# Two-layer graph attention and label convolution on one core: the second layer's attention weights scaled by GpSimd in place of VectorE

### What is the reference?

```python
h = maximum(layernorm(x), 0)
# GAT layer 1: 4 heads of 128; GAT layer 2: 1 head of 256
def gat_layer(x, mask, W, a_src, a_dst, bias, concat):
    xl = (x @ W).reshape(B, N, H, F)
    e = leaky_relu(asrc[:, :, None] + adst[:, None], 0.2)   # asrc, adst: xl times a_src, a_dst
    attn = softmax(where(mask, e, -1e9), axis=1)
    out = einsum('bsdh,bshf->bdhf', attn, xl)               # then concat or mean of heads, + bias
mask = (adj > 0) | eye(N)
x = x + gat_layer(elu(gat_layer(h, mask, W1, ...)), mask, W2, ...)
h = maximum(layernorm(x), 0)
x = x + h + einsum('bni,doi->bno', h, weights) + take(bias, adj).sum(2)
```

### Which lines change?

`normalise2` is taken out of VectorE's list, where it stood between `elu_max` and `low_rows1`, and put into GpSimd's list ahead of `normalise1`. GpSimd multiplies by the reciprocal as a second tensor, spread over the 128 columns, where VectorE took it as a scalar per partition. The waits are the same two: for the reciprocal (`s_rsum2`), and for TensorE to have read the buffer two graphs ago (`s_P2T`). The lag is 3 in GpSimd's list and was 4 in VectorE's, since GpSimd's slot `t` runs beside TensorE's slot `t` with `normalise1` at lag 0 and VectorE's `recip1` at lag 1; in both lists P2 of a graph comes right after the reciprocals of the same slot.

```diff
+            def normalise2(g, p):
+                pool.wait_ge(s_rsum2, g + 1)
+                if after(g, 2):
+                    pool.wait_ge(s_P2T, g - 1)
+                pool.tensor_tensor(P2[p][:, :], L2[p][:, :], rsum2[p][:, :].broadcast_to([128, 128]),
+                                   ALU.mult).then_inc(s_P2, 1)
...
             pipeline(pool, [(add_bias2, 2), (low_h, -2), (inverse_std2, 4), (inverse_std1, -3), (mask_off_diagonal, -2), (low_h2, 5),
-                            (normalise1, 0), (split_h1, 1), (low_w1, -3), (low_w2, 0)])
+                            (normalise2, 3), (normalise1, 0), (split_h1, 1), (low_w1, -3), (low_w2, 0)])
...
-            def normalise2(g, p):
-                dve.wait_ge(s_rsum2, g + 1)
-                if after(g, 2):
-                    dve.wait_ge(s_P2T, g - 1)
-                dve.tensor_scalar(P2[p][:, :], L2[p][:, :], rsum2[p][:, :], None, ALU.mult).then_inc(s_P2, 1)
...
-                           (elu_max, 2), (normalise2, 4), (low_rows1, -1), (release1, -4), (layer_norm1, -2), (leaky1, 0),
+                           (elu_max, 2), (low_rows1, -1), (release1, -4), (layer_norm1, -2), (leaky1, 0),
```

### Where does the old version spend its time?

How to read it: one execution, slowest core, us unless ns; L and a number is a source line. 1 busy time by engine, 2 the same in 40 slices (tenths; PEclk the granted TensorE clock), 3 DMA queues, 4 the chain that set the end, 5 groups by cost and what they waited for, 6 DMA issues and landing times.

```text
span 513.4 us, 15065 instructions
## 1 busy us (share of the span) xinstructions
PE 484.8 (94%) x3428; PEld 418.7 (82%) x3428; DVE 460.9 (90%) x1821; ACT 439.9 (86%) x1604; POOL 387.2 (75%) x556
## 2 busy tenths in 40 slices
PE   4498999999999999999999999999999999999875
PEld 1377898898888888888888888888888889888754
DVE  7878989999999999999999999999999999998763
ACT  2378999999999999999999999999999999988841
POOL 3266887888888878887887878887887888887641
PEclk9999999999999999999999999999999999999996
DMA  8100111111110111111110111111111111000011
GB/s 224 54 32 3 34 34 52 55 45 43 52 52 21 52 52 52 52 32 52 52 46 27 52 52 52 32 52 52 42 32 51 52 52 52 2 24 23 21 42 42
DMA packets 29149, 23.73 MB, mean 46 GB/s; under 512 B 1976, under 2 KB 28860, under 8 KB 29120
## 3 DMA queue, kind: packets, MB, share of 16 engines
q1 hardware_dynamic: 27328, 21.44, 13.6%
q10 hardware_dynamic: 1792, 1.98, 1.6%
HBM read 14.56 MB, written 8.39 MB: 45 GB/s over the span
## 4 chain that ended last, share of the span: by engine, by line
PE 86%; issue 4%; ACT 3%; DVE 2%; POOL 2%; ACTq 1%; DMA 0%; DVEq 0%; POOLq 0%
PE pA L914 10%; PE pY L926 6%; PE pY L927 6%; PE pY L928 6%; PE pX L888 6%; PE pX L887 6%; PE pX L889 6%; PE pC L951 5%; PE pA L907 5%; PE pH L868 4%; PE pH L959 3%; PE pF L970 3%; PE pF L972 3%; PE pF L971 3%; PE pZ L896 3%
## 5 line engine op out<-in xcount | busy, mean ns | idle before, releaser
L449 ACT ACTIVATE L<-L,nmax 128x128 f32<-128x128 f32 x256 | 101.1, 432 | 0.0
L332 POOL TENSOR_TENSOR h_lo<-h,h_hi 128x512 fp32r<-128x512 f32 x64 | 84.1, 1314 | 20.4 <-ACT h_hi L503 19.8
L355 POOL TENSOR_TENSOR hT_lo<-hT_f,hT_hi 128x256 fp32r<-128x256 f32 x64 | 47.4, 740 | 52.8 <-ACT hT_hi L432 52.7
L926 PE MATMUL pY<-w_hi,h_hi 128*128 128x258 f32 x256 | 76.4, 298 | 1.3 <-POOL h_lo L332 1.2
L927 PE MATMUL pY<-w_lo,h_hi 128*128 128x258 f32 x256 | 72.7, 284 | 0.0
L928 PE MATMUL pY<-w_hi,h_lo 128*128 128x258 f32 x256 | 72.4, 283 | 0.0
L348 POOL TENSOR_TENSOR P<-L,rsum 128x512 f32<-128x512 f32 x64 | 66.5, 1039 | 5.6 <-DVE rsum L741 5.6
L914 PE MATMUL pA<-PT,xl 128*128 128x128 f32 x512 | 67.5, 275 | 0.5 <-ACT PT L457 0.5
L914 PEld LDWEIGHTS pA<-PT,xl 128*128 128x128 f32 x512 | 63.0, 192 | 0.7 <-ACT PT L457 0.7
L735 DVE CUSTOM_DVE_ANT_0 L<-pZ,L 128x128 f32<-128x128 f32 x256 | 58.5, 281 | 1.0 <-ACT L L444 0.9
L449 ACT ACTIVATION_READ_ACCUMULATOR L<-L,nmax 128x1 f32 x256 | 59.1, 231 | 0.0
(11 more groups left out here) (156 smaller groups left out, 1688.5 us busy)
## 6 DMA issues: line engine op xcount, KB each, us to landing
x_all<-in_x SPq DMA_DIRECT2D x32, 256.0 KB, 2.8
out<-x_all SPq DMA_DIRECT2D x32, 256.0 KB, 2.2
adj_all<-in_adj SPq DMA_DIRECT2D x32, 128.0 KB, 2.6
x_all<-in_L_gnn_W ACTq DMA_DIRECT2D x2, 512.0 KB, 5.5
rhs<-lhs SPq DMA_DIRECT2D x64, 6.0 KB
rhs<-lhs SPq DMA_DIRECT2D x64, 1.0 KB
x_all<-in_L_gnn_weights ACTq DMA_DIRECT2D x2, 256.0 KB, 8.3
x_all<-in_L_gnn_att_src ACTq DMA_DIRECT2D x1, 128.0 KB, 6.0
```

The lines of the kernel that those rows point to most:

```text
L332: pool.tensor_tensor(h1_lo[p][:, :, :].rearrange("p a b -> p (a b)"), h1[p][:, :], h1_hi[p][:, :, :].rearrange("p a b -> p (a b)").bitcast ...
L449: last = act.activation(L1[p][:, h, :], L1[p][:, h, :], ACT.Exp, bias=nmax1[p][:, h:h + 1], scale=-1.0, accum_out=sum1[p][:, h:h + 1])
L926: pe.matmul(pY[:, 0:C2], h1_hi[p][:, k, :], w2_hi[:, k, :], start=(k == 0), stop=False)
```

### What were the times without the change?

| | us |
|---|---|
| median of 3 runs | 515.46 (514.21 to 515.85) |
| profiled execution | 515.12, of which the span is 513.4 |
| PE busy | 484.8 (94%) |
| DVE busy | 460.9 (90%) |
| ACT busy | 439.9 (86%) |
| POOL busy | 387.2 (75%) |

### Did it help?

Faster: a run takes 1.7% less time than it did.

| | before | after |
|---|---|---|
| median of 3 runs, us | 515.46 (514.21 to 515.85) | 506.38 (506.33 to 506.76) |
| profiled execution, us | 515.12 | 506.33 |
| span, us | 513.4 | 504.6 |
| ratio of the times | 1 | 0.9831 (0.9804 to 0.9859) |

The account below looks back on a forecast made before the run. TensorE's slots were taken to bound the kernel. Slots -8.35, start -0.3 and end +0.4 gave -8.2 us, taken as -8.1 for rough edges: 515.1 to 507.0 us, 80% range 505.0 to 511.5.

Parts of the forecast that it names:

- Both excesses: TensorE slots longer than the short 7.145 us: 0.17 and 0.41 us, together 0.58 us per four graphs.
- -8.35 us in the slots: 56 slots (turns through TensorE's steps) all fall to 7.145 us from 408.47 us in total, saving 8.35 us.
- -0.3 us at the start: The slot before 62.11 us has the same late `hn`; some 0.3 us more gained.
- +0.4 us at the end: In the last slots P2's scaling is on the chain; GpSimd makes each of two slots 0.2 us later.
- 0.40 us for GpSimd's operation: Duration of P2's scaling on GpSimd, estimated at 403 ns, taken as 0.40 us, between bounds 191 and 755 ns.
- `hn` at about 1.65 us into the slot: VectorE's layer 1 norm, ready by about 1.65 us, while TensorE asks for it at 2.69.
- What the 0.40 costs: GpSimd's added work ahead of P1's scaling and `split_h1` costs nothing, up to about 0.70 us.
- the 0.34 us stand before L868: TensorE's wait before transposing `hn` in a short slot, reckoned to swallow a further 0.34 us of P1's lateness.
- The price of 0.94 us: Duration of GpSimd's P2 scaling from which the kernel was forecast to be slower than before.
- The floor of 7.145 us from ScalarE's chain: Shortest slot, 7.145 us: TensorE's `hn` transposes wait for ScalarE to read the same PSUM bank, untouched by the change.
- All four: Rivals: one excess stays, 0.11; nothing changes, 0.07; slower by the hold, 0.05; slower by GpSimd, 0.04.
- the fourth, P1 made late by GpSimd: Rival: GpSimd's narrow product costs nearly as much as the wide; at 1.04 us, 520.9 us; chance 0.04.

Follow-up runs that it names:

- the halves: Kernel before the change, VectorE still scaling P2, but GpSimd scaling P1 in two halves of two heads: 508.8 us, ratio 0.9876.
- the unheld operation: Changed kernel plus a spare statistics instruction over 128 constant columns on VectorE where it had scaled P2: 507.5 us, ratio 0.9851.
- the repeat: Changed kernel measured once more, with nothing altered: 506.7 us, ratio 0.9843 to the kernel before.
- the reordered kernel: Changed kernel with TensorE's P2 and layer 2 norm transposes between the projection's halves and ScalarE's mask instruction later: 498.1 us, ratio 0.9673.

### Why was the prediction right, point by point?

- *The cause.* "Both excesses thus begin with L780 being held behind L348": shown by the halves (excess gone with VectorE's work unchanged) and by the unheld operation (work back, no excess).
- *-8.35 us in the slots.* It was 7.75. All slots but the first of them fell to 7.145; the first stayed at 7.65 (7.60 before), where 7.15 was reckoned. The half microsecond is that one slot. TensorE waits for P1 in it, and it takes 7.29 us without the scaling, 7.65 with it and 8.02 with it twice: in this one slot of the 56 GpSimd's piece costs its full 0.36 us from start to start. The prediction had reckoned it like the others.
- *-0.3 us at the start.* 0.93. The slot that the forecast named, the one before the first row, took 6.67 us before and 6.32 after: 0.35 less, as put. Another 0.53 us lie ahead of the fourth slot, and these are TensorE's clock by all that the traces show. In the first slot of the kernel (from 22.75 us before, 23.20 after) the matmuls go at the slower of two paces, 0.43 us from start to start where the same matmuls go at 0.23 us later; so TensorE isn't at full speed there, though the page's row of the clock has a 9 for every slice but the last. The full level is recorded from 26.7 us on in the kernel before and from 24.9 in the changed one. The fast pace comes with it, and work that the change doesn't touch is done sooner. The last projection matmul of that slot and the eight matmuls that sum the weights of layer 2, before and after:

```profile
24.89 0.63 PE L889 MATMUL pX<-w_hi,hT_lo 128*128 128x512 f32 x1
...
25.74 2.37 PE L855 MATMUL pY<-x_all,minus_ones 128*128 128x256 f32 x8
```

```profile
25.16 0.39 PE L890 MATMUL pX<-w_hi,hT_lo 128*128 128x512 f32 x1
...
25.61 1.89 PE L856 MATMUL pY<-x_all,minus_ones 128*128 128x256 f32 x8
```

That it isn't the change's doing, the other runs show. Over the twelve traces the full level comes between 24.4 and 27.9 us, and the fourth slot starts between 41.9 and 43.7 us, the later the later the level came, to within 0.2 us. The earliest, 24.4 and 41.9, is the run with P2 on VectorE by the operation with two inputs, whose first row stood at 61.27 us, as early as in the changed kernel; the latest, 27.9 and 43.7, is the one with no scaling. No run set the clock on purpose, so what it is worth is read off these traces: about half a microsecond of the gain of 8.8 us in span. It makes up the later start of the run with the spare statistics, too (the fourth slot at 43.7 us in place of 42.3), but not that of the run with the halves (42.5).
- *+0.4 us at the end.* 0.11 less than before in the first trace and 0.12 more in the repeat. That the step is on the chain there is right (0.42 us of the wait go when it isn't done at all); that GpSimd does it later than VectorE by something that shows isn't.
- *0.40 us for GpSimd's operation*, from the product four times as wide and the one-column operation: 397 ns.
- *`hn` at about 1.65 us into the slot*: 1.25 to 1.55. Asked for at 0.37: 0.44 to 0.46.
- *The sum.* That 507.0 was so near is in part luck: the slots gave 0.6 us less than forecast, the end 0.5 us more and the start 0.6 us more, most of that by the clock, which the forecast didn't have. The mechanism doesn't hang on that.
- *What the 0.40 costs.* Nothing in the 55 full slots, as put. The limit beside it, "anything up to about 0.70 costs nothing", was near the mark, by a working with a wrong step: "the 0.34 us stand before L868 would swallow a further 0.34". By that step a late P1 had more room than a late `h1_lo`, which gave the 0.70. The runs show P1 to be the nearer limit, since only 0.13 us can be swallowed: 0.52 + 0.13 = 0.65, and 0.72 from start to start cost 0.07 us a slot. The price of 0.94 us for the point from which the kernel is slower was too high, too, as it had nothing for the first slot and a fixed 0.4 us for the end. In whole kernels, 0.72 us in place of 0.36 cost 4.1 to 4.3 us and 1.06 cost 15.5 us, 1.3 and 1.7 us of that at the start. On a straight line between these two the gain is used up at some 0.86 us, which is an estimate.
- *The floor of 7.145 us from ScalarE's chain.* Right as to what sets it, as the reordered kernel shows, in which ScalarE reads the shared bank sooner; its worth was 0.15 us a slot (7.147 to 6.996, without the first).
- *The rivals.* All four are excluded by the slots; of the fourth, P1 made late by GpSimd, the first slot shows 0.36 us. The rule of the Trainium skill that offloading between these two might not help (Perfetto Trace Analysis, section "Optimizing Scalar/DVE Operations") is borne out by the holds, which are still there (`hn`, 918 ns), and not by the time: what is held now is an instruction that has a microsecond to spare.

### What carries over to other kernels?

An instruction whose duration swings between 0.28 and 1.1 us on the same shape, as here, is probably being held; look at what the other engine does in just that time, and then at what stands behind the held one, since a hold costs only what is urgent behind it. Here moving the work, or cutting the instruction that holds it in two, did the same in the loop. A part of a kernel that the change doesn't touch can still differ between two traces; compare the clock there before you count it as a gain. An idle stretch before a weight load isn't the array's idle time: take the distance from matmul to matmul, with the wait and without it, before you count it as a gain or as slack.

### What did the runs show of the hardware?

- Two forms of VectorE operations on SBUF alone, product with a per-partition scalar and product followed by a minimum with a second tensor, ended 0.1 to 0.15 us after GpSimd's running instruction (1.10 and 1.16 us where 0.28 and 0.35 are the shortest). A statistics operation on SBUF, beside GpSimd's two scalings, was not held in any of its 64 times (0.27 to 0.29 us).
- A held operation gets through between two GpSimd instructions that stand back to back, and at the first such place: after the first half of P1's scaling, 0.68 us in place of 1.09.
- The GpSimd instruction at whose start a held one gets through is itself a little longer. With P2 scaled twice, P1's scaling took 1.08 to 1.10 us in the 28 slots in which `hn` got through at its start, and 1.03 to 1.05 us in the others.
- The two levels of TensorE's clock show in the distance of like matmuls: 0.43 and 0.23 us for 512 columns in the first slots, and for `convolve` at the end, 1.64 us for seven at a granted clock of 0.50 and 0.89 us at 1.00.
- The wait of the split of `h1` for VectorE's `hn` (2.3 us in the waits above) isn't a hold: the split starts 1.39 to 1.40 us into the slot whether P1's scaling ended at 1.00 or at 1.40, just after ScalarE's high part of `h1`, which is done at 1.32.
